# The last key tile of an attention block shares the slot of the tile two ahead

**Profiler page.** One profiled execution on the slowest core, in us unless ns is written; L12 is line 12 of the kernel. 1 busy time (PEld: TensorE's weight loads), 2 busy tenths in 40 slices (PEclk: granted clock), 3 DMA queues, 4 the chain that ended last, 5 costly groups with the idle time before them and its releaser, 6 DMA issues.

```text
span 2260.1 us, 65681 instructions; the slowest of 8 cores (2244.7 to 2260.1 us)
## 1 busy us (share of the span) xinstructions
PE 2086.3 (92%) x30578; PEld 1315.2 (58%) x30578; DVE 746.6 (33%) x1925; ACT 1337.6 (59%) x1666; POOL 218.2 (10%) x181
## 2 busy tenths in 40 slices
PE   6899999988889989999578999999999999999997
PEld 3455555555555555555344666666666666666665
DVE  3443333344343353443313133322322233222321
ACT  1689999998999999999798222222222222222222
POOL 2000000000000000000211222211121222211100
PEclk8899999999999999999779999999999999999999
DMA  9400200003000000000870511111001111111000
GB/s 147 71 12 7 38 7 12 19 5 60 8 12 19 7 24 8 12 10 27 155 131 22 100 47 47 47 47 48 27 21 47 47 47 47 48 47 47 19 13 26
DMA packets 52643, 89.77 MB, mean 40 GB/s; under 512 B 3216, under 2 KB 35984, under 8 KB 51344
## 3 DMA queue, kind: packets, MB, share of 16 engines
q0 software_dynamic: 16784, 33.56, 9.5%
q1 hardware_dynamic: 35584, 52.00, 6.9%
HBM read 93.94 MB, written 25.17 MB: 53 GB/s over the span
## 4 chain that ended last, share of the span: by engine, by line
PE 58%; ACT 33%; DVE 7%; DMA 1%; issue 1%; POOL 0%; POOLq 0%; ACTq 0%; DVEq 0%; SPq 0%
ACT work L568 33%; PE ps L949 20%; PE ps L967 19%; PE ps L416 5%; PE ps L770 5%; PE ps L620 3%; PE ps L551 3%; DVE qkv L457 2%; DVE stat L481 1%; DVE work L578 1%; DVE work L462 1%; PE ps L976 1%; PE ps L476 1%; PE ps L813 1%; DVE work L645 1%
## 5 line engine op out<-in xcount | busy, mean ns | idle before, releaser
L568 ACT ACTIVATE work<-ps,cb 128x1024 bf16<-128x1024 f32 (+3 forms) x1152 | 1092.7, 1090 | 115.4 <-PE ps L551 72.3
L957 ACT ACTIVATE work<-ps,b_s 128x256 bf16<-128x256 f32 x512 | 242.3, 473 | 763.4 <-PE ps L949 763.4
L620 PEld LDWEIGHTS ps<-qkv,work 64*128 64x128 bf16 x16896 | 451.8, 95 | 291.6 <-PE ps L620 76.5
L620 PE MATMUL ps<-qkv,work 64*128 64x65 bf16 x16896 | 589.7, 193 | 23.0 <-issue 9.0
L949 PE MATMUL ps<-work,xT 128*128 128x256 bf16 x4096 | 530.6, 273 | 0.4 <-issue 0.4
L967 PE MATMUL ps<-qkv,work 128*128 128x512 bf16 x1984 | 509.0, 379 | 0.0
L949 PEld LDWEIGHTS ps<-work,xT 128*128 128x128 bf16 x4096 | 400.7, 98 | 155.5 <-issue 0.5
L551 PE MATMUL ps<-qkv 64*128 64x512 bf16 x2016 | 380.3, 374 | 78.7 <-ACT work L568 73.6
L416 PE MATMUL ps<-xT,work 64*128 64x512 bf16 x1008 | 297.1, 378 | 4.1 <-DVE stat L481 3.5
L417 PE MATMUL ps<-xT,work 64*128 64x512 bf16 x1008 | 297.3, 378 | 0.0
L967 PEld LDWEIGHTS ps<-qkv,work 128*128 128x128 bf16 x1984 | 192.9, 98 | 164.1 <-ACT work L957 0.2
(11 more groups left out here) (64 smaller groups left out, 1151.7 us busy)
## 6 DMA issues: line engine op xcount, KB each, us to landing
work<-x SPq DMA_DIRECT2D x16, 1024.0 KB, 5.1
out<-work SPq DMA_DIRECT2D x15, 1024.0 KB, 4.0
attn_s<-work SPq DMA_DIRECT2D x64, 128.0 KB, 1.8
xT<-w POOLq DMA_DIRECT2D x8, 1024.0 KB, 15.9
work<-attn_s SPq DMA_DIRECT2D x16, 512.0 KB, 6.3
qkv<-w POOLq DMA_DIRECT2D x16, 512.0 KB, 7.9
xT<-xb POOLq DMA_DIRECT2D x7, 1024.0 KB, 44.0
work<-wqk POOLq DMA_DIRECT2D x7, 512.0 KB, 5.4
```

Source lines behind the costliest of these rows:

```text
L568: lambda: sc.activation(pb, ps, AF.Exp, bias=cb[:, 8 * p + g : 8 * p + g + 1], scale=0.125),
L620: r = t.matmul(bank(6 + h)[:, 65 * c : 65 * c + 65], pbuf[i % NP][rows, 512 * h + 128 * c : 512 * h + 128 * c + 128], w[rows, o : o + 65], ...
L957: lambda: sc.activation(hbuf[ui % 4], bank(4 + ui % 2)[:, 0:TB], AF.Gelu, bias=b1[:, hc : hc + 1]),
```

**Starting point.**

| | before |
|---|---|
| time, median of 3 (lowest to highest) | 2255.2 us (2254.0 to 2259.86) |
| the profiled execution's own time / its span | 2261.6 us / 2260.1 us |
| TensorE matmuls busy | 2086.3 us (92%) |
| ScalarE busy | 1337.6 us (59%) |
| VectorE busy | 746.6 us (33%) |
| GpSimd busy | 218.2 us (10%) |
| chain that ended last | TensorE 58%, ScalarE 33%, VectorE 7% |
| exps (L568) | 1152, busy 1092.7 us, first at 32.3 us, last at 1234.7 us |

**Task.**

```python
scores = jnp.einsum('bqhd,bkhd->bhqk', q * scale, k) + bias   # causal
attn_weights = jax.nn.softmax(scores, axis=-1)
attn_output = jnp.einsum('bhqk,bkhd->bqhd', attn_weights, v)
out = attn_output.reshape(b, s, d) @ c_proj_kernel.T + c_proj_bias
...
x = _layernorm(x + attention(x))
x = _layernorm(x + gelu(x @ w1 + b1) @ w2 + b2)
```

**Patch.** A block has 4g + 3 units instead of 4g + 4. The unit of tile 4g + 1, which leaves the first 128 columns of each head's 512 free, takes the 128 columns of tile 4g + 3 there: its scores, one exp over both heads' 512 columns, its mask and its value products. The last unit of a block is now that of tile 4g + 2. One count of units further on, the `need` of the early output projection, is lowered from i + 62 to i + 60.

```diff
--- before.py
+++ after.py
@@ -527,7 +527,7 @@
     blocks = [(p, g) for g in range(NG) for p in range(2)]
     blocks += [(p, g) for p in range(2, NPAIR) for g in range(NG)]
     turn_of = {x: k for k, x in enumerate(blocks)}
-    units = [(p, g, j) for p, g in blocks for j in range(4 * g + 4)]
+    units = [(p, g, j) for p, g in blocks for j in range(4 * g + 3)]
     NU = len(units)
     t_st = {}
     t_ex = {}
@@ -537,30 +537,36 @@
     attC_free = [None] * 4
     t_attn = {}
 
-    def first_col(g, j):
-        return max(0, 128 * (j - 4 * g))
+    def tiles(g, j):
+        q0 = max(0, 128 * (j - 4 * g))
+        return [(j, q0, q0)] + ([(j + 2, 0, 384)] if j == 4 * g + 1 else [])
 
     def put_scores(i):
         p, g, j = units[i]
-        c0 = first_col(g, j)
         u = i % 2
 
         def go():
             a = b = None
-            for h in range(2):
-                b = t.matmul(
-                    PS[:, 1024 * u + 512 * h + c0 : 1024 * u + 512 * h + 512],
-                    k2[p][64 * h : 64 * h + 64, 128 * j : 128 * j + 128],
-                    q2[p][64 * h : 64 * h + 64, QB * g + c0 : QB * g + QB],
-                    start=True, stop=True)
-                a = a or b
+            for jt, a0, q0 in tiles(g, j):
+                for h in range(2):
+                    o = 1024 * u + 512 * h + a0
+                    b = t.matmul(
+                        PS[:, o : o + 512 - q0],
+                        k2[p][64 * h : 64 * h + 64, 128 * jt : 128 * jt + 128],
+                        q2[p][64 * h : 64 * h + 64, QB * g + q0 : QB * g + QB],
+                        start=True, stop=True)
+                    a = a or b
             return a, b
         t_st[i] = pe.put(go, t_ex.get(i - 2), t_qk[p, 0, g], t_qk[p, 1, g])
         order[1] = True
 
     def put_exp(i):
         p, g, j = units[i]
-        c0 = first_col(g, j)
+        c0 = min(a0 for _, a0, _ in tiles(g, j))
         u = i % 2
         pb = pbuf[i % NP].rearrange("p (h c) -> p h c", h=2)[:, :, c0:]
         ps = PS[:, 1024 * u : 1024 * u + 1024].rearrange("p (h c) -> p h c", h=2)[:, :, c0:]
@@ -574,9 +580,10 @@
         def mask():
             a = b = None
             for h in range(2):
-                q = pbuf[i % NP][:, 512 * h + c0 : 512 * h + c0 + 128]
-                b = v.tensor_tensor(q, q, tri_s, ALU.mult)
-                a = a or b
+                for _, a0, _ in tiles(g, j):
+                    q = pbuf[i % NP][:, 512 * h + a0 : 512 * h + a0 + 128]
+                    b = v.tensor_tensor(q, q, tri_s, ALU.mult)
+                    a = a or b
             return a, b
         return dve.put(mask, tok, ld_tri)
 
@@ -607,23 +614,25 @@
     def put_half(i, swap, first):
 
         p, g, j = units[i]
-        last = j == 4 * g + 3
+        last = j == 4 * g + 2
         w = va[(p // 2) % 2]
 
         def go():
             r = a = None
-            for c in range(max(0, j - 4 * g), 4):
-                for half in range(2):
-                    h = half ^ swap
-                    o = 260 * j + 65 * (2 * (p % 2) + h)
-                    rows = slice(64 * half, 64 * half + 64)
-                    r = t.matmul(bank(6 + h)[:, 65 * c : 65 * c + 65],
-                                 pbuf[i % NP][rows, 512 * h + 128 * c : 512 * h + 128 * c + 128],
-                                 w[rows, o : o + 65], start=first and j == 0 and c == 0,
-                                 stop=not first and j == 4 * g + c, skip_group_check=True)
-                    a = a or r
+            for jt, a0, q0 in tiles(g, j):
+                for c in range(q0 // 128, 4):
+                    for half in range(2):
+                        h = half ^ swap
+                        o = 260 * jt + 65 * (2 * (p % 2) + h)
+                        rows = slice(64 * half, 64 * half + 64)
+                        pc = 512 * h + a0 + 128 * c - q0
+                        r = t.matmul(bank(6 + h)[:, 65 * c : 65 * c + 65],
+                                     pbuf[i % NP][rows, pc : pc + 128],
+                                     w[rows, o : o + 65], start=first and j == 0 and c == 0,
+                                     stop=not first and jt == 4 * g + min(c, 2), skip_group_check=True)
+                        a = a or r
             return a, r
-        after = (t_p[i], t_v[p // 2, j], *((uev_tok[0], *t_va) if j == 0 else ())) if first else ()
+        after = (t_p[i], *(t_v[p // 2, jt] for jt, _, _ in tiles(g, j)), *((uev_tok[0], *t_va) if j == 0 else ())) if first else ()
         tok = pe.put(go, *(after if first else (first_half.pop(i),)))
         if first:
             first_half[i] = tok
@@ -894,7 +903,7 @@
             if p == NPAIR - 1 and g == 3:
                 load_at(0)
             if p == NPAIR - 1 and g == 6:
-                add_steps(proj_steps(0, True) + [(10.0, lambda: None)] + turn_steps(0, True), i + 62, 0)
+                add_steps(proj_steps(0, True) + [(10.0, lambda: None)] + turn_steps(0, True), i + 60, 0)
         run_halves()
         if i + 1 < NU:
             p1, g1, _ = units[i + 1]
```

**Estimate beforehand.** ScalarE's exponentials were taken to bound the stretch: 20.5 us of fixed cost saved, 18 us after the early blocks, less 2 to 3 us for pushed work, so 2255.2 - 15.5, about 2239.5 us, range 2230 to 2252 us.

**Effect.** Faster: a run takes 1.4% less time than it did.

| | before | after |
|---|---|---|
| time, median (lowest to highest) | 2257.34 us (2254.0 to 2259.86), four executions | 2226.03 us (2225.43 to 2226.66), three executions |
| ratio, with its 95% interval | | 0.9862 (0.9842 to 0.9882) |
| the profiled execution's own time / its span | 2261.6 / 2260.1 us | 2226.66 / 2225.1 us |
| exps | 1152, busy 1092.7 us | 1088, busy 1081.1 us |
| end of the last exp, median of the cores | 1224.2 us | 1193.1 us |

The kernel is 31 us faster, twice what was forecast. Executions in which the cores of a die ran at a lower clock are left out of every time and ratio in this document.

What follows compares the result with a forecast made beforehand.

Steps and rivals of the forecast that it cites:

- what goes is 968 + 511 - 1159 = 320 ns of fixed cost in each of 64 blocks: In each block's diagonal, exps of 768 and 256 columns become one of 1159 ns, saving 20.5 us in all.
- TensorE still has 9 us of room: From 550 to 650 us ScalarE is busy 97.01 of 100 us, while TensorE at full clock has 9 us spare.
- The eight blocks without a gain: About eight blocks before 150 us, where ScalarE waits for projections, gain nothing; 18 of 20.5 us remain.
- The deduction of 2 to 3 us for steps pushed together: With 1152 units becoming 1088, some filling projections move to block boundaries and stall ScalarE, taking 2 to 3 us off.
- the 56 blocks counted: The blocks after about 150 us, expected to follow ScalarE and gain 0.32 us each, 18 us together.
- a boundary stall, 4.04 us at 608.66: At a block boundary the chain leaves ScalarE for 4.04 us, with ScalarE idle for at most 2.99 us.
- The way to the other side: Ten more block boundaries force projections, stalling ScalarE 3 us each, giving 2267 us; slower had a chance of 0.08.

**Why the prediction was wrong.**

The direction was right and the size half of the real one: 15.5 us forecast, 31 us measured (ratio 0.9862, 0.9842 to 0.9882).

**The failed step: "what goes is 968 + 511 - 1159 = 320 ns of fixed cost in each of 64 blocks".** It priced the lost unit at the ScalarE time that its exp took, and at nothing the wait behind that exp. As ScalarE time it was too much: neighbouring exps overlap, and from start to start the fixed part of one is 0.14 us. As the price of the unit it was too little: 0.67 us net in each block of pairs 2 to 4. Two runs show that the exp's own time was hardly on the path at all. With the last tile's exp widened from 256 to 768 columns in the old kernel, the time rose by 2 us (ratio 1.0009, 0.9993 to 1.0025), not by the 24 us that ScalarE's exps were busy longer (1092.8 to 1116.8 us); its idle time shrank by 22.4 us instead. With the change kept but its shared exp split into two instructions again, so that all 1152 exps were there, the ratio to before was 0.987 (0.9849 to 0.9892) against 0.9862.

**The main cause of the 31 us: the fourth diagonal unit itself is gone, the slot in which ScalarE waited for TensorE.** In TensorE's program a full round stands between the scores of two units: value products of an earlier unit and projection steps, paced by units and not by the exp's length. In the old kernel, between 355 and 770 us, the exp of the last tile was followed by the next one after 1.006 us on the mean, with ScalarE idle for 0.508 us of it and TensorE for 0.09 us, although the exp itself took half a microsecond. The four diagonal exps took 3.609 us from start to start, the three after the change 2.812. The 0.797 us less, minus 0.126 us by which the wide tiles of a block grew, is 0.67 us per block. The lead, by which a block's first exp starts earlier than in the old kernel (median of the cores), grew by 16.0 us in the 24 blocks of pairs 2 to 4, 0.67 each.

**"TensorE still has 9 us of room" in 100** was right as a mean and misled as a price. Behind the last tile's exp TensorE was the engine that was late; the chain there runs through it. Keeping the projection steps out of the last two units of the old kernel's blocks won 7.2 us in the 16 blocks of pairs 2 and 3 (the lead went from 3.8 to 11.0), and 8.1 us in a second run with the same program there, where the change won 9.8 (from 3.0 to 12.8): about three quarters of the gain or a little more can be had by moving the filling alone. Without steps behind it the last tile still held ScalarE for 0.675 us, its exp lasting 0.49. Whether the rest of the gain is this bare round of scores, value products and waits was not tried; it stays open.

**The eight blocks without a gain** before 150 us were forecast rightly: the lead at 146 us was -2.6 us, and two runs of the old kernel with its filling moved, whose programs agree up to there, differ by 2.4 us. Behind these blocks the lead grew at once, by 2.8 us in the four blocks up to 235 us.

**The deduction of 2 to 3 us for steps pushed together** stood for a real cost, and too small: the 0.126 us per block by which the wide tiles grew come to 7 us over the 56 blocks counted (an estimate, as it was measured between 355 and 770 us). Its reading of a boundary stall, 4.04 us at 608.66 in which the chain leaves ScalarE, was wrong. ScalarE went on with exps there, in the timeline (start, length, group, idle time ahead):

```profile
592.47 26.09 ACT L568 ACTIVATE work<-ps,cb 128x1024 bf16<-128x1024 f32 x27 [0.45 <-PE ps L551]
619.16 30.97 ACT L568 ACTIVATE work<-ps,cb 128x1024 bf16<-128x1024 f32 x32 [0.59 <-PE ps L551]
```

The block ends only at 619 us, and up to 618.56 ScalarE was idle once, for 0.04 us ahead of 612.70.

**The way to the other side**, ten more stalls at block boundaries, did not show in the changed kernel, but something like it exists: keeping steps out of the last two units in all pairs brought a lead of 14.8 us by the start of pair 5, of which 8.1 us were left at pair 7 (ratio 0.9971). Not all of that loss need be steps without room: on the slowest core the granted clock of TensorE was 0.97 from 770 to 1045 us, where the old kernel had 1.00. Doing so in pairs 0 to 3 alone kept its lead, 9.5 us at the start of pair 4 and 8.7 us at pair 7.

**What in the profile would have told it:** before the change 105.7 us of idle time stood ahead of the wide exps, 63.4 us of it ended by score matmuls, and the narrow exps had only 6.3 us ahead of them. The wait that a short instruction leaves is booked to its successor. Reading starts rather than durations, exp by exp across the end of a block, gives 1.07 us for the narrow one at 649.56 us, where its duration is 0.57.

**What to carry to other kernels.**

In a pipeline of two engines over two slots, a short piece on one engine can cost what the other engine does between two hand-overs, as here, and not its own duration; read it from start to start, together with the idle time that is booked to the piece behind it. Before pricing a merge, ask whether it takes away work or a slot: lengthen the short piece, and if the time stays, its work is not the price and the slot may be. Filling work that is paced by count goes into short slots as much as into long ones; keeping it out of the short ones paid here only where the other slots had room for it. Pacing it by the time that each slot can hide would be the next thing to try; no run here did.

**What the runs showed of the hardware.**

Exps of 1024 columns have a duration of 1.14 us (median, between 351 and 1015 us of the kernel before) and start 0.996 us after one another when nothing is waited for: neighbours overlap by 0.14 us, so that durations summed are more than the engine's time (all 1152 durations add up to 1255.5 us on the slowest core, their union is busy for 1092.7 us). Exps of 768 columns are followed after 0.783 us, so 256 columns cost 0.213 us and the fixed part, start to start, is 0.996 - 4 x 0.213 = 0.14 us (an estimate from these two medians). The Trainium skill, in "ScalarE: Activation LUTs" (section What ACT_TABLE_LOAD costs), has 0.833 ns for each element, to which this trace's 0.213 us for 256 agrees, and an overlap of about 93 ns for back-to-back instructions, where this trace shows 140 ns; the measured one holds here.
